# MLP scales spread by TensorE, another order of loads and steps, and xn added to unit 1's mixed tiles by accumulating DMAs

## The chip, the cores and the metric

One Trainium2 chip, 8 cores. Every core runs the same program on its own two of the 16 sequences and shares nothing with the others. The metric is device time in microseconds (us) of the slowest core. The kernel before takes 216.03 us, the median of 3 runs (215.63 to 216.22).

## The reference

```python
xn = layernorm(x)
out = x + attn(xn) + ffn(xn)
# attn (RWKV6 time mix; 16 heads of 16 channels):
xx = shift(xn) - xn
xxx = xn + xx * maa_x
m = tanh(xxx @ maa_w1)              # five blocks of 32 columns
xf = xn + xx * (maa_f + m_f @ maa_w2[f])      # f = w, k, v, r, g
r, k, v = xr @ W_r, xk @ W_k, xv @ W_v;  g = silu(xg @ W_g)
w = time_decay + tanh(xw @ decay_w1) @ decay_w2
y_t = r_t @ (S + u * k_t v_t^T);  S = S * exp(-exp(w_t)) + k_t v_t^T   # per token and head
attn = (groupnorm(y) * g) @ W_o
# ffn (int32 weights, a scale for each 128 rows and column):
w1 = (fc1_q - 128) * fc1_scales;  w2 = (fc2_q - 128) * fc2_scales
ffn = xn + 0.5 * (silu(layernorm(xn) @ w1 + b1) @ w2 + b2)
```

x is (16, 512, 256), the MLP is 256 to 1024 to 256, and the recurrence over the 512 tokens is computed in blocks of 8 tokens.

## The kernel before, in words

A core's 2 x 512 tokens are four units of 256 tokens, 0 to 3. Channels lie on the partitions, so a tile of a unit is 128 x 2 x 256. The order of work on each engine is written out by hand; engines meet at semaphores only, and each runs its list in order. Steps of unit n, named by their functions:

- `moments`, `layer_norms`, `normalise`, `xn_turn`, `xn`: LayerNorm statistics (VectorE), their power functions (GpSimd), scaled tokens (ScalarE), transposition (TensorE), copy to `xnT`. x comes in three loads: unit 0, unit 1, units 2 and 3 (`load_x(2)`, counted by `moments(2)`).
- `shift`, `mix_rank`, `rank`, `mixes`, `mix_g`, `mix`: xx, xxx, the low-rank product and tanh, five products into PSUM, and ScalarE's copy to `mixed[f]` with the bias maa_f. `scale_mix` multiplies by xx on VectorE. Then xn is added: for units 0 and 1 by VectorE (`add_early`), for 2 and 3 by an accumulating DMA that GpSimd issues (`add_xn`, L433). `mixed_up` (L324) is the wait of who reads it.
- `project` (v, k, r, g), `decay_rank`, `decay_out`, `decays`; `levels` (VectorE) makes decayed keys and receptances for blocks of 2, 4 and 8; `scores` (TensorE); `inside_first`, `inside_last` (VectorE) give the part of y from inside the blocks.
- `keys_by_token`, `values_by_token`, `rises` (128 small products), `odd_rises` (ScalarE), `even_rises`, `scan` (VectorE) give the state at each block's start; `times_r` in four parts g (VectorE, 2048 columns each) and `sum_y` (TensorE) turn it into y.
- `y_out`, `squares`, `group_var`, `inverse`, `deviation` (ScalarE, a square root), `group_rstd`, `group_norm`, `gate`, `output`: GroupNorm over heads, gate, and the output product, one unit late.
- `second_norm`, `z_turn`, `z`, `split_z`, `mlp_in` (four pairs of 12 products, fp32 as three rounded products), `mlp_silu`, then eight products per 128 tokens in `output_mlp` (L641).

After units 0 and 1 are started by hand, a loop s = 1, 2 does unit s's middle, unit s+1's front and unit s-1's end; a tail does unit 3. PSUM is a ring of 7 banks filled in the order of `tiles()`; before TensorE fills a bank, whoever reads the tile seven places earlier must be done (`bank_free`).

The weights: fc1_q (1 MB) and the scales, copied to all 128 partitions by a 1 MB load each, come from HBM. ScalarE subtracts 128 (`centre`, L954), VectorE multiplies (`scale_fc1`, L1124; `scale_fc2`, L1136), ScalarE rounds to `fc1_hi` (L1005), VectorE makes `fc1_lo` (`split_fc1`, L1130). The fc2 scales are loaded over fc1's buffer when that is free (L379).

Of the kernel before, what the change touches and what calls it, by code (L numbers as in the profile page):

```python
# [16 lines left out]
P = 128  # L17
# [40 lines left out]
BY_VECTOR = {*SCORES, *RISES, *OUTS, "var", "rstd"}  # L58


def tiles():

    def of(u, *names):
        return [(name, u) for name in names]

    last = UNITS - 1
    order = of(0, "xn", *RANKS) + of(1, "xn") + of(0, *MIXES[:-1], "v", "td", "mg", "k", "dw", "r")
    order += of(1, *RANKS) + of(0, "g") + of(1, *MIXES) + of(2, "xn") + of(0, *SCORES, "kt", "vt", "z")
    order += of(1, "v", "td") + of(0, *RISES) + of(1, "k", "dw", "r", "g") + of(2, *RANKS)
    order += of(0, *FCS) + of(1, "z", *SCORES)  # L70
    for s in range(1, last):
        n, q = s + 1, s - 1
        order += of(s, "kt", "vt") + of(q, "var") + of(n, *MIXES[:-1]) + of(s, FCS[0]) + of(n, "mg") + of(s, *RISES)
        order += of(s, *FCS[1:3])
        if n < last:
            order += of(n + 1, "xn")
        order += of(s, FCS[3]) + of(q, "rstd") + of(n, "v", "td", "k", "dw", "r", "g") + of(q, *OUTS) + of(n, "z")
# [4 lines left out]
    order += of(s, "kt", "vt") + of(q, "var") + of(s, FCS[0], *RISES, *FCS[1:]) + of(q, "rstd")  # L82
    return order + of(q, *OUTS) + of(s, "var", "rstd")
# [23 lines left out]
def time_mix_and_mlp(nc, x, vectors, time_maa_w1, time_maa_w2, decay_w1, decay_w2, w_proj, w_o,  # L107
                     fc1_q, fc1_s, fc2_q, fc2_s, fc2_b, out):
    ctx = ExitStack()
    with ctx:  # L110
# [223 lines left out]
        def _(sp):  # L334
# [13 lines left out]
            with nc.allow_non_contiguous_dma(reason="weights, once"):  # L348
# [40 lines left out]
        def _(pool):  # L389
# [9 lines left out]
            nc.gpsimd.memset(one[:], 1.0)  # L399
            nc.gpsimd.memset(eps_sb[:], EPS)  # L400
# [49 lines left out]
            for n in range(2, UNITS):  # L450
# [4 lines left out]
        def _(pe):  # L455
# [66 lines left out]
            def project(n, f, name):  # L522

                mixed_up(pe, n, f)
                if n == 0:
# [5 lines left out]
                    (w[:, c, half_w(a)], mixed[f][:, c]) for c in range(CT)])])  # L531

# [159 lines left out]
            mixes(0)  # L692
            project(0, V_, "v")
# [23 lines left out]
            mlp_in(0, 0)  # L717
            sum_y(0, 0)
            mlp_in(0, 2)
            sum_y(0, 1)  # L720
            mlp_in(0, 4)
            sum_y(0, 2)
            mlp_in(0, 6)
            sum_y(0, 3)
            z_turn(1)
            scores(1)
            for s in range(1, UNITS - 1):
# [3 lines left out]
                group_var(q)  # L731
                mixes(n)
                mlp_in(s, 0)
                mix_g(n)
                rises(s)
# [5 lines left out]
                group_rstd(q)  # L741
# [3 lines left out]
                project(n, K_, "k")  # L745
                decay_out(n)
# [38 lines left out]
        def _(act):  # L785
# [165 lines left out]
            def centre(loaded, count, weights, centred):  # L951

                act.wait_ge(loaded, count)
                activation(weights, weights.bitcast(I32), ACT.Copy, bias=-128.0).then_inc(centred, 1)  # L954

            def mlp_silu(u, f):
# [3 lines left out]
                if u == 1 and f == 0:  # L960
                    act.wait_ge(fc2_ready, 1)
# [31 lines left out]
            centre(fc1_loaded, 32, fc1, fc1_centred)  # L993
# [10 lines left out]
            act.wait_ge(fc1_scaled, 1)  # L1004
            activation(fc1_hi[:, :, :].rearrange("p a n -> p (a n)"), fc1, ACT.Copy).then_inc(fc1_rounded, 1)  # L1005
# [14 lines left out]
            centre(fc2_loaded, 16, fc2_sb[:, :, :].rearrange("p a n -> p (a n)"), fc2_centred)  # L1020
# [6 lines left out]
            squares(0)  # L1027
            z(1)
            for s in range(1, UNITS - 1):
                n, q = s + 1, s - 1  # L1030
                keys_by_token(s)
                values_by_token(s)
                for f in MIX_ORDER[:-1]:
# [11 lines left out]
                values(n)  # L1045
                decay_rank(n)
# [15 lines left out]
            deviation(u - 1)  # L1062
            odd_rises(u)
            grows(u)
            mlp_silu(u, 0)
# [3 lines left out]
            mlp_silu(u, 6)  # L1069
            residual(u - 1)  # L1070
# [6 lines left out]
        def _(dve):  # L1077
# [54 lines left out]
            def scale_fc2():  # L1132
                dve.wait_ge(fc2_centred, 1)
                dve.wait_ge(fc2_scales_loaded, 16)
                fc2 = fc2_sb[:, :, :].rearrange("p a n -> p (a n)")
                tt(fc2, fc2, sc2, ALU.mult).then_inc(fc2_ready, 1)  # L1136
# [231 lines left out]
            moments(1)  # L1368
            shift(0)
            mix_rank(0)  # L1370
            centre_wv()
            moments(2)
            for f in MIX_ORDER:
                scale_mix(0, f)
                add_early(0, f)
            shift(1)
            mix_rank(1)
            scale_fc1()
# [3 lines left out]
            add_early(1, V_)  # L1382
            scale_mix(1, W_)
            add_early(1, W_)
            split_fc1()
            inside_first(0)
            for f in MIX_ORDER[2:]:
                scale_mix(1, f)
                add_early(1, f)
# [3 lines left out]
            split_z(0)  # L1393
            shift(2)
            mix_rank(2)
            times_r(0, 0)
            times_r(0, 1)
            times_r(0, 2)
            levels(1)
            times_r(0, GROUPS - 1)  # L1400
            scale_fc2()
            carry_over(1)
            y_out(0)
            split_z(1)
            for s in range(1, UNITS - 1):
                n, q = s + 1, s - 1
                inside_first(s)
                inverse(q)
                inside_last(s)
                for f in MIX_ORDER:  # L1410
                    scale_mix(n, f)
                even_rises(s)
                scan(s)
                times_r(s, 0)
                times_r(s, 1)
                group_norm(q)
                times_r(s, 2)
                gate(q)
                times_r(s, 3)
                carry_over(s + 1)  # L1420
                if n + 1 < UNITS:
# [9 lines left out]
            inside_first(u)  # L1431
            inverse(q)
            inside_last(u)
            even_rises(u)
            scan(u)
            times_r(u, 0)
            group_norm(q)
            times_r(u, 1)
# [60 lines left out]
```

## Time and profile before

| what | value |
|---|---|
| median of 3 runs | 216.03 us |
| the profiled execution, its own time | 215.49 us |
| its span on the slowest core (core 2) | 213.7 us |
| spans of the 8 cores | 207.8 to 213.7 us |
| TensorE busy, granted clock over the span | 182.2 us, 0.936 |
| VectorE, ScalarE, GpSimd busy | 154.0, 124.6, 26.7 us |

Matmul time is counted in the busy time of TensorE whatever its clock; a granted clock of 1.00 is 2.4 GHz and 0.50 is 1.2 GHz. A timeline row gives the start, the duration (of a merged group, from its first start to its last end where the group is unbroken), the engine, the line, the operation with its tiles and shapes, how many, and in brackets the idle time ahead of it with what ended it. The 1.8 us between the profiled execution's own time and the span lie outside of the first and last instruction.

### The profile page before, as it was taken

The page shows a single profiled execution, that of the slowest core. Times are in us where ns is not written, and L with a number is a line of the kernel's source. Part 1 is how long each engine was busy: PE and PEld are TensorE (multiplying, and loading weights), DVE is VectorE, ACT ScalarE, POOL GpSimd, SP SyncE. Part 2 cuts the span into 40 slices and gives each one's busy share as a digit, 9 for nine tenths or more (in the row PEclk, how much of TensorE's full clock was granted, in tenths as well). Part 3 has the DMA queues.
Part 4 walks back from the last instruction along what each step waited for, and adds up shares of the span by engine and source line. Part 5 has one row for each costly group of instructions (what it writes and reads, how often), then busy time and mean ns, then how long its engine had stood idle before and what let it go on. Part 6 is the DMA issues. An engine that isn't in the chain of part 4 may idle for free. (4 is left out here: it accounts for less than half of the span.)

```text
span 213.7 us, 4042 instructions; the slowest of 8 cores (207.8 to 213.7 us)
## 1 busy us (share of the span) xinstructions
PE 182.2 (85%) x1602; PEld 135.8 (64%) x1602; DVE 154.0 (72%) x261; ACT 124.6 (58%) x239; POOL 26.7 (12%) x65
## 2 busy tenths in 40 slices
PE   7665999929769794988699999939899999699993
PEld 6334667717537653768367777738468878676882
DVE  3395499599999959606999928619998369994512
ACT  2337497995946376878278145993294179940400
POOL 2588100000000000632000000622000000000000
PEclk9978799996979999559999999997999999999999
DMA  4999500013000000292100010393000010000101
GB/s 94 242 344 308 156 5 0 2 55 144 0 3 0 0 3 0 43 157 34 20 0 2 3 49 2 53 147 52 0 0 0 0 52 3 3 0 0 51 2 49
DMA packets 8979, 11.09 MB, mean 52 GB/s; under 512 B 928, under 2 KB 8448, under 8 KB 8704
## 3 DMA queue, kind: packets, MB, share of 16 engines
q1 hardware_dynamic: 6240, 8.21, 12.5%
q0 software_dynamic: 2720, 2.62, 8.6%
q8 instruction: 13, 0.21, 0.5%
q14 instruction: 6, 0.05, 0.1%
HBM read 7.16 MB, written 1.05 MB: 38 GB/s over the span
## 5 line engine op out<-in xcount | busy, mean ns | idle before, releaser
L1290 DVE TENSOR_TENSOR z_buf<-start,rk 128x2048 f32<-128x2048 f32 x16 | 36.2, 2285 | 0.1
L641 PE MATMUL ring<-fc_sb,y 128*128 128x256 f32 x128 | 29.2, 381 | 0.0
L1167 DVE TENSOR_TENSOR mixed<-mixed,xx 128x512 f32<-128x512 f32 x20 | 13.4, 689 | 20.1 <-ACT mixed L843 20.1
L461 PE MATMUL ring<-hT_hi,fc_hi 128*128 128x256 f32 x64 | 21.5, 336 | 6.9 <-ACT y L965 6.9
L641 PEld LDWEIGHTS ring<-fc_sb,y 128*128 128x128 f32 x128 | 24.0, 190 | 3.9 <-issue 0.8
L433 POOL DMA_DIRECT2D mixed<-xnT x10 | 12.4, 1829 | 111.2 <-DVE mixed L1167 111.2
L461 PEld LDWEIGHTS ring<-hT_hi,fc_hi 128*128 128x128 f32 x64 | 14.1, 220 | 11.1 <-ACT y L965 8.8
L461 PE MATMUL ring<-hT_hi,fc_lo 128*128 128x256 f32 x64 | 20.0, 312 | 0.0
L612 PE MATMUL y_ps<-z_buf,gather 128*32 128x256 f32 x256 | 16.7, 384 | 3.8 <-DVE z_buf L1290 3.8
L461 PE MATMUL ring<-hT_lo,fc_hi 128*128 128x256 f32 x64 | 19.9, 311 | 0.0
L965 ACT ACTIVATE y<-ring,vec 128x256 f32<-128x256 f32 x32 | 13.2, 477 | 8.9 <-PE ring L461 8.8
L843 ACT ACTIVATE mixed<-ring,vec 128x256 f32<-128x256 f32 x40 | 15.4, 496 | 4.1 <-PE ring L502 3.4
L461 PE MATMUL ring<-xxx,w_sb 128*128 128x256 f32 (+1 forms) x32 | 9.6, 437 | 5.6 <-DVE xxx L1160 5.6
L461 PEld LDWEIGHTS ring<-hT_lo,fc_hi 128*128 128x128 f32 x64 | 14.1, 221 | 0.0
L461 PEld LDWEIGHTS ring<-hT_hi,fc_lo 128*128 128x128 f32 x64 | 14.0, 219 | 0.0
L612 PEld LDWEIGHTS y_ps<-z_buf,gather 128*32 128x32 f32 x256 | 6.9, 109 | 11.1 <-DVE z_buf L1290 4.9
L461 PE MATMUL ring<-mixed,wv_sb 128*128 128x256 f32 x32 | 9.0, 432 | 2.4 <-DVE mixed L1172 2.4
L461 PEld LDWEIGHTS ring<-xxx,w_sb 128*128 128x128 f32 (+1 forms) x32 | 4.5, 157 | 9.1 <-issue 4.7
L584 PE MATMUL ring<-vx,kt_sb 32*32 32x128 f32 x512 | 9.3, 342 | 1.1 <-DVE p L1231 0.7
L899 ACT ACTIVATE vx<-ring,here 128x512 f32<-128x512 f32 x16 | 9.8, 717 | 0.6 <-PE ring L567 0.6
L1280 DVE TENSOR_TENSOR_SCAN start<-grow,start 128x1056 f32<-128x1056 f32 x4 | 9.4, 2357 | 0.4
L584 PEld LDWEIGHTS ring<-vx,kt_sb 32*32 32x32 f32 x512 | 7.3, 117 | 3.4 <-ACT hT_hi L828 1.2
(148 smaller groups left out, 368.0 us busy)
## 6 DMA issues: line engine op xcount, KB each, us to landing
mixed<-xnT POOLq DMA_DIRECT2D x10, 256.0 KB, 5.9
y<-fc_s SPq DMA_DIRECT2D x2, 1024.0 KB, 8.8
y<-fc_q SPq DMA_DIRECT2D x1, 1024.0 KB, 9.9
fc_sb<-fc_q SPq DMA_DIRECT2D x1, 1024.0 KB, 11.8
out<-resid SPq DMA_DIRECT2D x3, 256.0 KB, 2.8
x_sb<-x SPq DMA_DIRECT2D x2, 256.0 KB, 4.6
x_sb<-x SPq DMA_DIRECT2D x1, 512.0 KB, 7.5
wv_sb<-W_v SPq DMA_DIRECT2D x1, 256.0 KB, 5.7
```

Source lines behind the costliest of these rows:

```text
L433: nc.gpsimd.dma_start(mixed[f][:, :, :], xnT[:, :, tok(n, 1)], accum_op=ALU.add).then_inc(mix_added[f], 16)
L461: last = nc.tensor.matmul(ring[0:rows, AT[name, u] % RING, part], w, m, start=start, stop=stop)
L584: last = nc.tensor.matmul(to, kt_sb[tokens, t, keys], vx[tokens, :, t, keys], start=True, stop=True)
L612: last = nc.tensor.matmul(y_ps[rows, g // 2], gather[:, k], z[:, i * 2 + lo, a], start=(k == 0), stop=(k == STRIPES - 1))
L641: nc.tensor.matmul(out, y1[q % 2][:, f, t * P:(t + 1) * P], fc2_sb[:, f], start=(f == 0), stop=False)
L843: last = activation(mixed[f][:, a], pair(TILE_OF[f], n)[:, a], ACT.Identity, bias=vec[:, k:k + 1])
L899: last = activation(vx[:, i].rearrange("p t c -> p (t c)"), bank("vt", u), ACT.Copy, scale=here[:, i:i + 1])
L965: last = activation(y1[u % 2][:, f + k], pair(f"fc{f}", u)[:, k], ACT.Silu, bias=vec[:, FC1B + f + k:FC1B + f + k + 1])
L1167: tt(m, m, xx[:, :, :], ALU.mult).then_inc(mix_scaled, 1)
L1280: nc.vector.tensor_tensor_scan(s, grow[:, :, :].rearrange("p l i -> p (l i)"), s, 0.0, ALU.mult, ALU.add).then_inc(scan_done, 1)
L1290: tt(z_of(u, g)[:, :, :, :], start[:, g * lanes:(g + 1) * lanes, 0:BLOCKS].unsqueeze(3).to_broadcast([P, lanes, BLOCKS, STEP]), rk[u % 2][ ...
```

## The change

- `load_x(1)` goes ahead of W_v; a new load `sc1_row` brings the fc1 scales as one row of 2048 into partition 0; fc1_q moves up behind W_k; `load_x(2)` moves to the end of the first group of loads. The 1 MB load of spread fc1 scales is gone. The fc2 scales get a buffer of their own (`sc2`) and are loaded with fc2_q.
- TensorE spreads the fc1 scales: four products of a column of ones (K = 1) with 512 columns, into four ring banks (`SCALES`), after `mixes(0)`. VectorE does (q - 128) * scale in one instruction, four for fc1 and one for fc2. Both `centre` steps are gone, and fc2's goes to iteration s = 1 of the loop.
- ScalarE's rounding (L1005) goes to where `centre` was, and `split_fc1` to where `scale_fc1` was.
- `add_early` is gone for unit 1; GpSimd issues `add_xn(1, f)`.
- VectorE: `shift(0)`, `mix_rank(0)` ahead of `moments(1)`; `inside_first(0)` nearer to `levels(0)`; `split_z(0)`, `shift(2)`, `mix_rank(2)` ahead of `inside_last(0)`; `split_z(1)` ahead of `times_r(0, 2)`; in the loop `inside_last` follows `inside_first`, `inverse` stands ahead of the last `scale_mix`, and `group_norm` and `gate` follow all four `times_r`.
- ScalarE, in the loop: `mlp_silu(s, 0)` and `mix(n, G_)` go ahead of `odd_rises`, `deviation(q)` goes behind `values(n)`; in the tail `deviation(2)` goes behind the last `mlp_silu`.
- TensorE: `group_var(q)` behind `mix_g(n)`, `group_rstd(q)` behind `project(n, K_)`; the last `sum_y` of unit 0 go behind `scores(1)`.

```diff
-    order = of(0, "xn", *RANKS) + of(1, "xn") + of(0, *MIXES[:-1], "v", "td", "mg", "k", "dw", "r")
+    order = of(0, "xn", *RANKS) + of(1, "xn") + of(0, *MIXES[:-1], *SCALES, "v", "td", "mg", "k", "dw", "r")
...
-            if n < 2:
-                eng.wait_ge(mix_ready, n * COUNT + order(f))
+            if n < 1:
+                eng.wait_ge(mix_ready, order(f))
             else:
-                eng.wait_ge(mix_added[f], (n - 1) * 16)
+                eng.wait_ge(mix_added[f], n * 16)
...
+                sp.dma_start(sc1_row, fc1_s.rearrange("a n -> (a n)").unsqueeze(0)).then_inc(scales_loaded, 16)
+                load_x(1)
                 sp.dma_start(wp_sb[0][:], rows(w_proj[0])).then_inc(proj_loaded[0], 16)
-                load_x(1)
-                load_x(2)
                 sp.dma_start(dw1_sb[:], rows(decay_w1)).then_inc(decay_loaded, 16)
                 sp.dma_start(dw2_sb[:], decay_w2).then_inc(decay_loaded, 16)
-                for n in range(1, 4):
+                sp.dma_start(wp_sb[1][:], rows(w_proj[1])).then_inc(proj_loaded[1], 16)
+                sp.dma_start(fc1.bitcast(I32).rearrange("p (a n) -> p a n", a=CT), rows(fc1_q)).then_inc(fc1_loaded, 16)
+                for n in range(2, 4):
                     sp.dma_start(wp_sb[n][:], rows(w_proj[n])).then_inc(proj_loaded[n], 16)
-                sp.dma_start(fc1.bitcast(I32).rearrange("p (a n) -> p a n", a=CT), rows(fc1_q)).then_inc(fc1_loaded, 16)
-                sp.dma_start(sc1, spread(fc1_s.rearrange("a n -> (a n)"))).then_inc(fc1_loaded, 16)
+                load_x(2)
...
+            def spread_scales():
+
+                pe.wait_ge(scales_loaded, 16)
+                pe.wait_ge(consts_ready, 1)
+                for k, name in enumerate(SCALES):
+                    fill(name, 0, [(slice(0, BANK), ones_row[:], sc1_row[:, k * BANK:(k + 1) * BANK], True, True)])
...
             def scale_fc1():
-                dve.wait_ge(fc1_centred, 1)
-                tt(fc1, fc1, sc1, ALU.mult).then_inc(fc1_scaled, 1)
+                dve.wait_ge(fc1_loaded, 16)
+                for k, name in enumerate(SCALES):
+                    dve.wait_ge(tile_filled, after(name, 0))
+                    w = fc1[:, k * BANK:(k + 1) * BANK]
+                    nc.vector.scalar_tensor_tensor(w, w.bitcast(I32), -128.0, bank(name, 0), ALU.add, ALU.mult
+                                                   ).then_inc(dve_drained, 1)
...
                 for f in MIX_ORDER[:-1]:
                     mix(n, f)
-                deviation(q)
+                mlp_silu(s, 0)
+                mix(n, G_)
                 odd_rises(s)
                 grows(s)
-                mlp_silu(s, 0)
-                mix(n, G_)
                 mlp_silu(s, 2)
                 mlp_silu(s, 4)
                 if n + 1 < UNITS:
                     xn(n + 1)
                 mlp_silu(s, 6)
                 values(n)
+                deviation(q)
                 decay_rank(n)
```

## Rows read from the trace of the kernel before

**Rows 1.** Waits of TensorE: waited for, us in total, times, longest.
```profile
PE ring L461 <- ACT y L965: 6.9, 3, 3.4
PE ring L461 <- DVE xxx L1160: 5.6, 2, 3.1
```

**Rows 2.** Timeline of TensorE: the starts that follow an idle stretch.
```profile
45.90 1.05 PE L461 MATMUL ring<-mixed,dw_sb 128*64 128x256 f32 x4 [3.09 <-DVE p L1225]
60.55 2.99 PE L461 MATMUL ring<-xxx,w_sb 128*128 128x256 f32 x8 [3.07 <-DVE xxx L1160]
83.95 1.15 PE L502 MATMUL ring<-m_sb,w_sb 32*128 32x256 f32 x16 [2.83 <-DVE p L1231]
105.34 1.07 PE L612 MATMUL y_ps<-z_buf,gather 128*32 128x256 f32 x16 [1.67 <-DVE z_buf L1290]
142.69 0.39 PE L461 MATMUL ring<-hT_hi,fc_hi 128*128 128x256 f32 x1 [3.45 <-ACT y L965]
150.99 1.07 PE L612 MATMUL y_ps<-z_buf,gather 128*32 128x256 f32 x16 [0.72 <-DVE z_buf L1290]
```

**Rows 3.** Granted clock: the core's mean, then two stretches (PEclk after the engines).
```profile
core 2: 213.7 us, clock 0.936
84.00:96.00 12.00, 11.25 (x172) 8.94 (x172) 4.97 (x12) 8.42 (x16) 5.12 (x4) 0.57 0.61 88
142.00:148.00 6.00, 5.31 (x29) 5.26 (x30) 4.51 (x10) 3.58 (x10) 1.20 (x1) 0.72 0.62 92
```

**Rows 4.** Timeline of VectorE, units 0 and 1.
```profile
18.52 0.72 DVE L1167 TENSOR_TENSOR mixed<-mixed,xx 128x512 f32<-128x512 f32 x1 [2.32 <-ACT mixed L843]
26.62 0.69 DVE L1167 TENSOR_TENSOR mixed<-mixed,xx 128x512 f32<-128x512 f32 x1 [2.68 <-ACT mixed L843]
42.53 2.29 DVE L1130 TENSOR_TENSOR fc_lo<-y,fc_hi 128x2048 fp32r<-128x2048 f32 x1 [2.36 <-ACT fc_hi L1005]
60.41 6.69 DVE L1290 TENSOR_TENSOR z_buf<-start,rk 128x2048 f32<-128x2048 f32 x3
72.75 2.28 DVE L1290 TENSOR_TENSOR z_buf<-start,rk 128x2048 f32<-128x2048 f32 x1
```

**Rows 5.** DMAs of SyncE: size and us from issue to landing, then two issues' starts.
```profile
x_sb<-x SPq DMA_DIRECT2D x1, 512.0 KB, 7.5
y<-fc_q SPq DMA_DIRECT2D x1, 1024.0 KB, 9.9
fc_sb<-fc_q SPq DMA_DIRECT2D x1, 1024.0 KB, 11.8
8.36 0.48 SPq L361 DMA_DIRECT2D y<-fc_q  x1
13.43 0.37 SPq L375 DMA_DIRECT2D fc_sb<-fc_q  x1
```

**Rows 6.** Accumulating DMAs of GpSimd: one issue, and the landing times of all ten.
```profile
98.75 1.20 POOL L433 DMA_DIRECT2D mixed<-xnT  x1 [6.08 <-DVE mixed L1167]
DMA to landing us min/median/max: 3.8/5.9/7.3
```

**Rows 7.** Stretches ahead of unit 1's split: us, PE, PEld, DVE, ACT, POOL busy, clock.
```profile
74.40:76.40 2.00, 1.31 (x19) 0.72 (x20) 2.00 (x2) 1.98 (x5) 0.00 (x0) 1.00 0.00 0
78.50:80.40 1.90, 1.90 (x17) 1.63 (x16) 0.00 (x0) 1.90 (x6) 0.00 (x0) 1.00 0.04 9
```

**Rows 8.** Timeline of ScalarE and VectorE in the middle of unit 2.
```profile
136.33 1.28 ACT L940 ACT_TABLE_LOAD   x1
144.01 2.15 DVE L1271 SCALAR_TENSOR_TENSOR start<-ring,parity,start 128x128 f32<-128x128 f32 x8
```

**Rows 9.** The tail: chain's table load, then timelines of ScalarE and TensorE.
```profile
181.64 1.28 ACT L965
184.38 1.71 ACT L948 ACTIVATE mixed<-g_sb,vec 128x256 f32<-128x256 f32 x4
185.36 0.38 PE L634 MATMUL ring<-ident,rstd_wide 128*128 128x128 f32 x2
```

More of the change, by code:

```diff
@@ L57 @@
 RISES = [f"rise{r}" for r in range(STRIPES)]
-BY_VECTOR = {*SCORES, *RISES, *OUTS, "var", "rstd"}
+SCALES = [f"scale{k}" for k in range(CT * F // BANK)]
+BY_VECTOR = {*SCALES, *SCORES, *RISES, *OUTS, "var", "rstd"}
 def tiles():
@@ L449, in _ @@
             layer_norms(2)
-            for n in range(2, UNITS):
+            for n in range(1, UNITS):
                 for f in MIX_ORDER:
@@ L717, in _ @@
             mlp_in(0, 0)
+            mlp_in(0, 2)
             sum_y(0, 0)
-            mlp_in(0, 2)
+            mlp_in(0, 4)
             sum_y(0, 1)
-            mlp_in(0, 4)
-            sum_y(0, 2)
             mlp_in(0, 6)
-            sum_y(0, 3)
             z_turn(1)
             scores(1)
+            sum_y(0, 2)
             for s in range(1, UNITS - 1):
@@ L730, in _ @@
                 values_by_token(s)
-                group_var(q)
+                if s == 1:
+                    sum_y(q, GROUPS - 1)
                 mixes(n)
@@ L745, in _ @@
                 project(n, K_, "k")
+                group_rstd(q)
                 decay_out(n)
@@ L992, in _ @@
             mix(0, G_)
-            centre(fc1_loaded, 32, fc1, fc1_centred)
+            drained(act, SCALES[-1], 0)
+            activation(fc1_hi[:, :, :].rearrange("p a n -> p (a n)"), fc1, ACT.Copy).then_inc(fc1_rounded, 1)
             keys(0)
@@ L1061, in _ @@
             values_by_token(u)
-            deviation(u - 1)
+            mlp_silu(u, 0)
             odd_rises(u)
             grows(u)
-            mlp_silu(u, 0)
             mlp_silu(u, 2)
@@ L1069, in _ @@
             mlp_silu(u, 6)
+            deviation(u - 1)
             residual(u - 1)
@@ L1367, in _ @@
             nc.vector.tensor_scalar(head_mean[:], head_mean[:], 1.0 / K, None, ALU.mult).then_inc(head_mean_ready, 1)
-            moments(1)
             shift(0)
             mix_rank(0)
+            moments(1)
             centre_wv()
             moments(2)
-            for f in MIX_ORDER:
+            for f in MIX_ORDER[:-1]:
                 scale_mix(0, f)
                 add_early(0, f)
+            scale_fc1()
+            scale_mix(0, G_)
+            add_early(0, G_)
             shift(1)
             mix_rank(1)
-            scale_fc1()
+            split_fc1()
             carry_over(0)
@@ L1388, in _ @@
                 scale_mix(1, f)
-                add_early(1, f)
+            split_z(0)
+            shift(2)
+            mix_rank(2)
             inside_last(0)
@@ L1392, in _ @@
             scan(0)
-            split_z(0)
-            shift(2)
-            mix_rank(2)
             times_r(0, 0)
             times_r(0, 1)
+            levels(1)
+            split_z(1)
             times_r(0, 2)
-            levels(1)
             times_r(0, GROUPS - 1)
-            scale_fc2()
             carry_over(1)
-            y_out(0)
-            split_z(1)
             for s in range(1, UNITS - 1):
@@ L1407, in _ @@
                 inside_first(s)
+                if s == 1:
+                    y_out(q)
+                inside_last(s)
+                for f in MIX_ORDER[:-1]:
+                    scale_mix(n, f)
                 inverse(q)
-                inside_last(s)
-                for f in MIX_ORDER:
-                    scale_mix(n, f)
+                scale_mix(n, G_)
                 even_rises(s)
                 scan(s)
-                times_r(s, 0)
-                times_r(s, 1)
+                for g in range(GROUPS):
+                    times_r(s, g)
                 group_norm(q)
-                times_r(s, 2)
                 gate(q)
-                times_r(s, 3)
                 carry_over(s + 1)
+                if s == 1:
+                    scale_fc2()
                 if n + 1 < UNITS:
@@ L1436, in _ @@
             times_r(u, 0)
+            times_r(u, 1)
             group_norm(q)
-            times_r(u, 1)
             gate(q)
```

46 lines of the change are left out of this document (17 added, 29 removed).

## The prediction

> **What bounds the kernel now.** I began with the busy shares: TensorE is busy for 182.2 of 213.7 us, VectorE for 154.0, so only TensorE is near its own bound, and the reader should ask of each stage when TensorE stands still and at what clock it runs. The waits of TensorE come next: the largest sum is for ScalarE's silu, then for VectorE's xxx [rows 1]. The timeline places them [rows 2]. Unit 0: 3.09 us before 45.90 and 3.07 before 60.55. Units 1 and 2: 2.83 before 83.95, 1.67 before 105.34, 3.45 before 142.69, 0.72 before 150.99. All idle stretches add up to 31.6 us. The second loss is the clock: a mean of 0.936 over 213.7 us is 13.7 us of work not done, 5.2 of them (0.43 x 12) in 84 to 96 and 1.7 (0.28 x 6) in 142 to 148 [rows 3]. Both stretches follow an idle of about 3 us, so an idle removed is often paid twice. Everywhere between 184 and 208 TensorE is full: the tail gains nothing unless it starts earlier.
>
> **The change, part by part.** I follow the new order against the old durations and compare at five marks.
>
> *Loads and unit 0's front, to the first scale_mix.* `shift(0)` need not wait for x of unit 1; it gains 1.4 us, but the normalisation of unit 1 then ends where it did, about 14.6, and `mixes(0)` queues behind its transposition: zero to 0.5 gained. The danger is `moments(2)`: it stands ahead of `scale_mix(0)` on VectorE and now needs the last load of the queue. Counted in bytes, 3.54 MB are issued up to and with it; in the old order the same 3.54 MB had landed with fc1_q at 8.36 + 9.9 = 18.3 [rows 5]. So x(2) lands at 18.3 instead of 4.2 + 7.5 = 11.7; its statistics take 1.8 us; `scale_mix(0, V)` starts at 20.1 instead of 18.52 [rows 4]: 1.6 later. Bounds: 0 if it lands by 16.7, and 9.5 if it lands with fc2_q, at 13.43 + 11.8 = 25.2 and a little after.
> The Trainium skill ("DMA: Bandwidth & Descriptors", "Queues, rings and completion order") says that each DMA engine takes the descriptors of a ring in order, though completions may cross. By it x(2) cannot be held up by what is issued after it, which gives the 18.3 and not the 26.
>
> *The scales.* The four products (K = 1, 512 columns) run beside TensorE's wait for `scale_mix`. No row has the shape; an fp32 product of 256 columns is spaced by 0.24 us, so 0.5 each and 2.0 together at 2.4 GHz, 4 at 1.2; below, 0.3 as for 32-row products. TensorE has 3 us free here (18.5 to 21.5), so I take 2.0, hidden; uncovered, it costs 2. On VectorE the four 512-column instructions cost 0.69 each, as other 128x512 operations [rows 4], 2.7 in all, and fill the hole of 2.68 us ahead of 26.62 [rows 4]. `split_fc1` (2.29) takes the slot of `scale_fc1` (2.29). ScalarE's rounding takes the slot of `centre`, but starts only when the last scale is drained, 28.1. So keys and receptances come 1.7 later than before and `levels(0)` ends at 39.2 instead of 37.5. What goes away behind it: VectorE's wait of 2.36 and split of 2.29 at 42.53 [rows 4], ScalarE's 1.98 at 40.5.
>
> *Unit 1's xn by DMA.* VectorE loses five 0.69 us additions, about 3.2 us with overlap. TensorE gains a wait: `project(1, V)` was ready at 40.85; now V is scaled at 39.9, and an add issued alone lands 3.8 us later, a queued one up to 7.3 [rows 6]. Behind it in TensorE's list stand `decay_rank(1)`, `rises(0)`, k, r and g. With 4.1 for the first, v runs at 44.3, td at 46.2, the rises at 47.2 (before 47.7), k at 49.2 (its add lands by 48.5), g ends at 56.1 instead of 57.5. The wait thus mostly replaces the 3.09 us before 45.90 [rows 2]; 7.3 for the first would cost 3 more.
>
> *Units 0 and 1's middle.* Since `mix_rank(2)` is ahead of `inside_last(0)`, xxx(2) is there at 49.3 and TensorE goes from g straight on: the 3.07 before 60.55 vanishes. VectorE: even rises from 51.4, scan, two `times_r` to 60.5 (before 65.0), `levels(1)`, which took 72.75 - 67.10 = 5.65 [rows 4], to 66.2. TensorE: rank(2), four `mlp_in` of 1.6, two `sum_y` of 1.0, to 66.5. Now `split_z(1)` is in front of `times_r(0, 2)` and is late: ScalarE must still do a silu (0.8), then `normalise(3)`, wo and b2 (2.0) and the four z copies (1.9) [rows 7], so the split starts at 70.9, VectorE idles 4.7 and TensorE, in `sum_y(0, 2)`, as long. Two `times_r` of 2.28 [rows 4] to 76.1, then `inside_first(1)` frees the bank for `mixes(2)` at 78.0 instead of 83.95: **6.0 gained**.
>
> *Unit 1 in the loop.* In the old order ScalarE put a table load, the root, odd rises, grow and another load between the mixes and `mlp_silu(s, 0)`, `mix(n, G)`. In the new one G follows at once. `squares(0)` holds the mixes to 80.6; they end at 83.6, rises then run to 86.5 at half clock, even rises, scan and a first `times_r` end at 93.8 instead of 105.3. But TensorE becomes the limit: mlp pairs 1 to 3 at half clock end at 93.8, v and td at 96.7, `sum_y(1, 0)` starts then instead of 105.34 [rows 2]: **8.7 gained so far** (11.3 at full clock). From here to `scores(2)` TensorE was full and stays so; fc2's scaling (2.3 on VectorE, instead of 2.29 earlier) has 5 us of room ahead of `output(0, 0)`.
>
> *Unit 2 in the loop.* Mixes end at 136.3 in the old time; silu and G, 1.5; `rises` wait for the banks till 136.3 and end at 138.2, so even rises start at 138.6 instead of 144.01 [rows 8], and the idle 3.45 and 0.72 of TensorE with the 1.7 of clock go. `sum_y(2, 0)` is at 145.7 in place of 150.99 [rows 2]: **5.3 gained**. The root and its two loads, 3 us, now stand between `values(n)` and `decay_rank(n)`: hidden, as tanh is wanted 3.3 us later (dw); uncovered they cost at most 3.0 a unit.
>
> *The tail.* Here the same move hurts. The load of 1.28 ahead of a silu (181.64 [rows 9]) goes, but `group_rstd(2)` waits for `deviation(2)`, now behind all silus and the gate's 1.71 [rows 9]. ScalarE: grow ends at 181.6, silu 0.75, gate 1.7, two silus 1.5, load 1.28, root 0.42: 187.25, against 185.36 [rows 9]. TensorE has nothing between 183.5 and then: **1.9 lost**, and after idles of that length the clock fell each time [rows 2, 3], **1.7 more**; bounds 1.9 to 4.
> ScalarE resumes 0.02 us behind a table load in every one of these rows (181.64 + 1.28, next at 182.94). The Trainium skill ("ScalarE: Activation LUTs", "What ACT_TABLE_LOAD costs") adds a drain of 1.38 us to each load; if that stood in front of the root, the tail would lose 1.4 more. The trace speaks against it.
>
> **Sum.** -8.7 - 5.3 + 3.6 + 0.2 (`group_rstd` now inside the full part) = -10.2. The profiled execution took 215.5 itself, 0.5 under the median of the runs, so 205.3 there and **205.8** as a median. Check by TensorE's account: idle 31.6 falls to 24.1, work grows by 2.0, half clock falls from 13.7 to between 6.4 and 10: -9 to -13.
>
> **The rivals.**
> 1. *The clock does not come back.* New idles of 3 us (18.5), 4.7 (69) and 3.7 (183.5) each start a stretch at 1.2 GHz, and the low-activity rises keep it. For it: 84 to 96. Against: fewer idles. Then only idle less scales is gained, 5.5: 210.5.
> 2. *Full clock from unit 1 on*: 11.3 for 8.7 and no fall in the tail: 201.5. For it: 148 to 208 at 1.00 throughout. Against: the 4.7 us hole.
> 3. *x(2) comes with the late loads*, at 26.2: 7.9 later than in the sum, with nothing behind to absorb it: 213.7. Against it, small loads overtook large ones, not the reverse.
> 4. *Slower: unit 1's adds starve beside a busy VectorE.* VectorE has no gap between 47.2 and 60.5. If GpSimd's issues of K, R and G got through only in its gaps, K would land at 64.6, not 48.5; k, r, g, rank(2), the MLP and z(1) follow with no slack: +15.4, 221. It decides from K at 59 (+10.2). Against it, the add issued at 98.75 took 1.20 us beside a working VectorE and landed after 3.9, within [rows 6]. The Trainium skill ("SBUF — State Buffer", the "DVE blocks DMA" trap) describes such starvation, for VectorE's two-port modes.
>
> **How the numbers follow.** The sum's case 0.45 (203 to 208.5), rival 1 0.25, rival 2 0.14, rival 3 0.08, rival 4 0.04, and 0.04 for gains lost in waits that I have not seen (half of it no gain at all). About 0.3% is what a measurement of this kernel can tell from no change. Rivals 1 and 2 and the sum are faster, 3 mostly: faster 0.94, same 0.01, slower 0.05 (rival 4 and a hundredth of the rest). The range 200.5 to 212.5 takes in rivals 1 and 2 and leaves 3 and 4 out.
>
> **What would show it.** Right: the first `scale_mix` near 20.1; no idle of VectorE before `inside_first(0)`; TensorE idle about 5 us for `times_r(0, 2)` near 70; `mixes(2)` near 78; `sum_y(1, 0)` near 97; no idle in unit 2's middle; and an idle ahead of `group_rstd(2)`. Wrong: x(2) landing after 20, an add of unit 1 taking over 8 us, TensorE waiting in the loop for tanh or for unit 1's adds.

## The result, and the profile of the changed kernel

The change makes the kernel faster: 207.5 us, the median of 4 runs (205.96 to 207.88), against 215.91 for the kernel before beside it. The ratio is 0.9565, with a 95% interval of 0.9489 to 0.9642: it is that of the executions in which neither die (a group of four cores) ran at a lower clock, here 206.5 us in the mean with a fifth run of 204.95, while one die did in the profiled execution and in all of the changed kernels in the first and the third group below, for which the median core of the other die is given. The profiled execution took 207.67 us itself, 7.8 less than the one before, with a span of 205.9 on the slowest core (core 3). Forecast were 205.8 and 10.2 less.

First the busy shares (busy time, share of the span, instructions), then the waits of TensorE (us in total, times, longest), which answer to [rows 1].

```profile
PE 183.2 (89%) x1610; PEld 136.8 (66%) x1610; DVE 151.8 (74%) x259; ACT 115.8 (56%) x233; POOL 33.7 (16%) x71
```

```profile
PE y_ps L619 <- DVE z_buf L1294: 5.0, 1, 5.0
PE ring L641 <- ACT rstd_wide L949: 3.5, 1, 3.5
PE ring L461 <- DVE mixed L1176: 3.3, 1, 3.3
...
PE ring L461 <- DMA mixed<-xnT: 1.7, 1, 1.7
```

The waits for silu and for xxx that led [rows 1] are gone (xxx has 1.1 left). The two largest now are new ones, and the change made both: `split_z(1)` ahead of `times_r(0, 2)`, and `deviation(2)` behind the silus. The timeline of TensorE says where they stand; it answers to [rows 2] and, from 175.11 on, to [rows 9].

```profile
15.48 3.59 PE L461 MATMUL ring<-y,ones_row 1*128 1x512 f32 x8
22.34 3.78 PE L461 MATMUL ring<-mixed,wv_sb 128*128 128x256 f32 x8 [3.27 <-DVE mixed L1176]
45.38 1.99 PE L461 MATMUL ring<-mixed,wv_sb 128*128 128x256 f32 x8 [1.68 <-DMA mixed<-xnT]
74.50 1.93 PE L619 MATMUL y_ps<-z_buf,gather 128*32 128x256 f32 x16 [4.96 <-DVE z_buf L1294]
79.55 1.15 PE L502 MATMUL ring<-m_sb,w_sb 32*128 32x256 f32 x16
96.89 1.07 PE L619 MATMUL y_ps<-z_buf,gather 128*32 128x256 f32 x16
128.25 2.42 PE L591 MATMUL ring<-vx,kt_sb 32*32 32x128 f32 x128 [0.77 <-ACT mixed L852]
138.66 1.07 PE L619 MATMUL y_ps<-z_buf,gather 128*32 128x256 f32 x16
175.11 0.69 PE L641 MATMUL ring<-ident,rstd_wide 128*128 128x128 f32 x2 [3.54 <-ACT rstd_wide L949]
175.59 5.94 PE L648 MATMUL ring<-fc_sb,y 128*128 128x256 f32 x16
181.46 1.93 PE L619 MATMUL y_ps<-z_buf,gather 128*32 128x256 f32 x32
200.20 0.38 PE L641 MATMUL ring<-ident,rstd_wide 128*128 128x128 f32 x2
```

In it: `mixes(2)` at 79.55, 4.4 earlier than in [rows 2]; `sum_y(1, 0)` at 96.89, 8.45 earlier; `sum_y(2, 0)` at 138.66, 12.33 earlier. Then the lead shrinks: `group_rstd(2)` at 175.11 is 10.25 earlier, and behind it 16 products of `output_mlp` take 5.94 us. The granted clock, in the column behind GpSimd's, answers to [rows 3].

```profile
84.00:96.00 12.00, 11.71 (x181) 10.53 (x181) 10.36 (x16) 7.61 (x19) 5.56 (x5) 0.72 0.78 112
128.00:134.00 6.00, 5.75 (x149) 5.27 (x150) 4.83 (x14) 4.98 (x12) 5.08 (x5) 0.72 1.00 143
174.00:182.00 8.00, 6.89 (x30) 5.28 (x34) 6.50 (x7) 3.02 (x6) 0.00 (x0) 0.61 0.01 2
```

The mean is 0.934, as before: the half clock has moved, not gone. 84 to 96 is better (0.72 for 0.57), the middle of unit 2 has the same 0.72 as [rows 3], and 174 to 182, full before, now loses 0.39 x 8 = 3.1 us of work.

VectorE's timeline, then ScalarE's in the tail (they answer to [rows 4] and [rows 9]):

```profile
19.14 1.41 DVE L1085 BATCH_NORM_STATS2 x_stats<-x_sb 128x6 f32<-128x256 f32 x4 [5.58 <-DMA x_sb<-x]
...
20.88 0.66 DVE L1171 TENSOR_TENSOR mixed<-mixed,xx 128x512 f32<-128x512 f32 x1
...
71.56 0.69 DVE L1121 TENSOR_TENSOR hT_lo<-hT,hT_hi 128x512 fp32r<-128x512 f32 x1 [4.35 <-ACT hT_hi L837]
```

```profile
173.34 1.28 ACT L949 ACT_TABLE_LOAD   x1
174.64 0.42 ACT L949 ACTIVATE rstd_wide<-var_inv 128x256 f32<-128x256 f32 x1
```

SyncE's load of x(2), with its us from issue (at 8.28) to landing, and GpSimd's first two adds of unit 1 in its timeline ([rows 5, 6]):

```profile
x_sb<-x SPq DMA_DIRECT2D x1, 512.0 KB, 10.8
```

```profile
41.19 2.65 POOL L433 DMA_DIRECT2D mixed<-xnT  x2 [13.35 <-DVE mixed L1171]
```

x(2) lands at 19.1, VectorE stands for it 5.58 us, and the scaling of V starts at 20.88. The split that was put ahead of `times_r(0, 2)` waits 4.35 us for ScalarE's rounded copy of z. In the tail the table load and the root are the last things before TensorE may go on.

### The profile page after: what moved, and what is told of

The parts are those of the page before. It is cut to its first block, busy times and chain, and to the rows that moved or that the text cites. A ratio compares the mean times of both kernels' runs of the same rounds, so it can differ in the third digit from the quotient of the medians.

```text
span 205.9 us, 4056 instructions; the slowest of 8 cores (200.4 to 205.9 us)
## 1 busy us (share of the span) xinstructions
PE 183.2 (89%) x1610; PEld 136.8 (66%) x1610; DVE 151.8 (74%) x259; ACT 115.8 (56%) x233; POOL 33.7 (16%) x71
## 4 chain that ended last, share of the span: by engine, by line
PE 65%; ACT 12%; DMA 7%; DVE 7%; issue 4%; SPq 3%; DVEq 0%; ACTq 0%
PE ring L461 27%; PE ring L648 15%; PE y_ps L619 8%; DMA x_sb<-x 5%; PE ring L591 4%; PE ring L654 4%; ACT mixed L852 3%; ACT vx L908 3%; PE ring L550 2%; DMA mixed<-xnT 2%; PE ring L574 1%; ACT y L967 1%; PE ring L561 1%; DVE z_buf L1294 1%; DVE mixed L1171 1%
## 5 line engine op out<-in xcount | busy, mean ns | idle before, releaser
L433 POOL DMA_DIRECT2D mixed<-xnT x15 | 18.6, 1928 | 86.6 <-DVE mixed L1171 86.6
L648 PE MATMUL ring<-fc_sb,y 128*128 128x256 f32 x128 | 31.5, 403 | 0.0
L648 PEld LDWEIGHTS ring<-fc_sb,y 128*128 128x128 f32 x128 | 25.7, 203 | 4.7 <-issue 0.8
L619 PE MATMUL y_ps<-z_buf,gather 128*32 128x256 f32 x256 | 17.6, 400 | 5.0 <-DVE z_buf L1294 5.0
L461 PE MATMUL ring<-hT_hi,fc_hi 128*128 128x256 f32 x64 | 20.4, 318 | 0.0
L461 PE MATMUL ring<-hT_hi,fc_lo 128*128 128x256 f32 x64 | 19.1, 299 | 0.0
L806 ACT ACTIVATE xn_tok<-x_sb,ln 128x256 f32<-128x256 f32 x8 | 4.4, 596 | 13.0 <-POOL ln L422 13.0
L461 PEld LDWEIGHTS ring<-mixed,wv_sb 128*128 128x128 f32 x32 | 6.9, 225 | 7.0 <-DVE mixed L1176 4.1
L1121 DVE TENSOR_TENSOR hT_lo<-hT,hT_hi 128x512 fp32r<-128x512 f32 x4 | 2.8, 692 | 10.2 <-ACT hT_hi L837 10.2
L1275 DVE SCALAR_TENSOR_TENSOR start<-ring,parity,start 128x128 f32<-128x128 f32 x32 | 8.6, 342 | 2.0 <-ACT start L924 1.9
## 6 DMA issues: line engine op xcount, KB each, us to landing
fc_sb<-fc_q SPq DMA_DIRECT2D x1, 1024.0 KB, 11.2
```

Of the source, the lines that this page charges most:

```text
L433: nc.gpsimd.dma_start(mixed[f][:, :, :], xnT[:, :, tok(n, 1)], accum_op=ALU.add).then_inc(mix_added[f], 16)
L461: last = nc.tensor.matmul(ring[0:rows, AT[name, u] % RING, part], w, m, start=start, stop=stop)
L619: last = nc.tensor.matmul(y_ps[rows, g // 2], gather[:, k], z[:, i * 2 + lo, a], start=(k == 0), stop=(k == STRIPES - 1))
L648: nc.tensor.matmul(out, y1[q % 2][:, f, t * P:(t + 1) * P], fc2_sb[:, f], start=(f == 0), stop=False)
L1275: last = nc.vector.scalar_tensor_tensor(s, own[:, :, t], parity[:, 0:1], s, ALU.mult, ALU.add)
```

## The experiments

A time of the first or the third group is the span of a median core, and not the time of the slowest core as elsewhere. In these terms the changed kernel has 202.9 us at its first timing and 202.9 and 203.6 (one for each die) in the second group, and the kernel before 211.5, 213.8 and 211.6 in the three groups. The changed kernel itself was not run in the first and the third group, so their gains are differences between groups, and one below 2 us settles nothing by itself. If the pair of the second group (213.8 and 202.9) is the yardstick, each gain of the first group is 2.3 us smaller than stated. The comparison inside one group is that of `c1_all` with `c0_after`, and it speaks for the gains as stated: 11.8 us for the three edits together, where their sum is 11.9.

**First group: each suspected loss taken out alone.** The theory was that the gain of the early part is real and is given back at two waits of the change's own making. TensorE's wait in the tail first (`e1_tail`):

```diff
-            group_rstd(u - 1)
             output_mlp(u - 1, 0)
+            group_rstd(u - 1)
```

> The changed kernel with one swap in the tail: TensorE runs output_mlp(2, 0) ahead of group_rstd(2). Theory: the idle of 3.5 us ahead of group_rstd(2) and the half clock behind it cost together 4.2 us; the 16 products fill the hole, the clock stays, so the time falls by 3.7 to 4.2 us and TensorE has no idle over 1 us between the last mlp_in and the end of unit 2's output. Rival: the wait only moves, because group_norm and gate on VectorE then hold output_mix(2, 0): a fall of 0 to 2 us.

Measured: 198.6 us, 4.3 less. TensorE's timeline of core 5:

```profile
171.91 3.62 PE L648 MATMUL ring<-fc_sb,y 128*128 128x256 f32 x16
175.62 0.44 PE L641 MATMUL ring<-ident,rstd_wide 128*128 128x128 f32 x2
...
178.91 1.13 PE L654 MATMUL ring<-wo_sb,y_sb 128*128 128x256 f32 x4 [0.63 <-DVE y_sb L1341]
```

The same 16 products, which took 5.94 behind the hole on core 3 of the changed kernel and 5.31 on its core 5, take 3.62 in it, and the hole is gone, for a new wait of 0.63. So the wait and its clock together cost about 4 us.

The split moved back (`e3_split`):

```diff
             levels(1)
-            split_z(1)
             times_r(0, 2)
             times_r(0, GROUPS - 1)
+            split_z(1)
```

> The changed kernel with split_z(1) behind times_r(0, 3) on VectorE instead of ahead of times_r(0, 2). Theory: the idle of TensorE of 4.96 us ahead of sum_y(0, 2) and of VectorE of 4.35 us are this one wait; times_r(0, 2) starts at 67.2 instead of 72.2, mixes(2) about 4.5 us earlier, less half clock around 74 to 78 (1.6 us): the time falls by 4 to 6 us. Rival: ScalarE's list (z(1), then values_by_token, squares, the mixes) sets mixes(2) and what follows, and under 2 us are left.

Measured: 198.1 us, 4.8 less, close to the whole 4.96 of TensorE's idle. This rests on the times, as the profile kept for this run has two cores at 342 us. That the wait goes with the edit is seen in the trace of `c1_all` below, which contains it and has no wait over 2.1 us. The split has nothing to win where it stood: its data come 4.35 us late.

x(2) ahead of fc1_q in the queue (`e2_x2`):

```diff
                 sp.dma_start(wp_sb[1][:], rows(w_proj[1])).then_inc(proj_loaded[1], 16)
+                load_x(2)
...
                 for n in range(2, 4):
                     sp.dma_start(wp_sb[n][:], rows(w_proj[n])).then_inc(proj_loaded[n], 16)
-                load_x(2)
```

> The changed kernel with load_x(2) ahead of the fc1_q load instead of last. Theory: x of units 2 and 3 lands by 14 us, scale_mix(0, V) starts near 16.6 instead of 20.88, less half clock at 20 to 26: mixes(2) 4 to 5 us earlier and the time falls by 4 to 5 us. Rival: fc1_q, which now lands some 1.6 us later (about 17.5), or the adds of unit 1 by DMA take over, and the fall is under 2 us.

Measured: 200.1 us, 2.8 less, where more was expected. VectorE did gain it: its statistics start at 15.31 and the scaling of V at 17.05, 3.8 earlier. TensorE (core 5) could not follow:

```profile
15.96 4.35 PE L461 MATMUL ring<-y,ones_row 1*128 1x512 f32 x8
20.25 3.78 PE L461 MATMUL ring<-mixed,wv_sb 128*128 128x256 f32 x8
```

Two stretches of the same core (busy times, then the granted clock):

```profile
18.00:20.00 2.00, 2.00 (x4) 0.39 (x2) 1.97 (x4) 1.29 (x5) 1.92 (x3) 0.67 1.07 316
20.00:24.00 4.00, 4.00 (x10) 2.56 (x9) 3.93 (x7) 0.98 (x2) 3.61 (x7) 0.50 0.92 283
```

The V product starts directly behind the scale products, with no idle: these are now what it waits for. And it takes 3.78 us where the same product takes 1.99 at full clock (at 45.38 above). The clock fell here although TensorE had not stood still since 14.40. It fell on six of the eight cores; on cores 1 and 7 it was 1.00 up to 24.

The clock by itself: passes on an idle tile put into the hole of the tail (`e6_clock`), later fewer of them (`e7_fill`, third group):

```diff
+            keep_clock(y_ps[:, 0], 12)
             group_rstd(u - 1)
             output_mlp(u - 1, 0)
```

> The changed kernel with 12 more products of no use on TensorE ahead of group_rstd(2), some 3.0 us at full clock inside its idle of 3.54 us; they are extra work, the wait for the root stays. Theory (the clock falls because TensorE stands still): output_mlp(2, 0) takes 3.6 us instead of 5.9, and the time falls by 2.3 us. Rival (the half clock there has another cause, or the extra products delay the rest): no change, or up to 0.5 us slower.

Measured: 202.8 us, no gain, a miss. Its timeline:

```profile
168.89 5.34 PE L689 MATMUL y_ps<-fc_sb 128*128 128x256 f32 x24
...
174.28 3.62 PE L648 MATMUL ring<-fc_sb,y 128*128 128x256 f32 x16
```

With 7 calls in place of 12 (`e7_fill`):

> The changed kernel with 7 products of no use ahead of group_rstd(2), where the earlier filling had 12: 24 passes took 5.34 us there and overran the hole of 3.5, 14 take 3.1 and fit. The wait for the root stays. Theory (standing still brings the clock down): output_mlp(2, 0) takes 3.62 us on every core instead of 5.3 to 5.9 on six of eight, and the time falls by 1.7 to 2.3 us. Rival: no change.

```profile
169.61 3.19 PE L689 MATMUL y_ps<-fc_sb 128*128 128x256 f32 x14
173.30 0.44 PE L641 MATMUL ring<-ident,rstd_wide 128*128 128x128 f32 x2 [0.51 <-ACT rstd_wide L950]
173.58 3.62 PE L648 MATMUL ring<-fc_sb,y 128*128 128x256 f32 x16
```

A call is an fp32 product and makes two passes. With 12 calls the clock is kept (3.62 in place of 5.3 to 5.9), but 5.34 us of filling overrun a hole of 3.5 by 1.8, and what the clock gives back is lost again. With 7 they take 3.19, leave 0.51 of idle, and the kernel has 201.2 us. The gain of 1.7 is within what lies between groups. What decides is the duration of the 16 products: 3.62 on all four cores of the die in both runs, where the changed kernel has it on two cores of eight in its first profile and on three of eight in that of `c0_after`.

**Second group: what brings the gain, and how much is left.** The kernel before with nothing but the loop's new order on TensorE, VectorE and ScalarE (`e4_loop`); the same moves on all three, here ScalarE's:

```diff
-                deviation(q)
+                mlp_silu(s, 0)
+                mix(n, G_)
                 odd_rises(s)
                 grows(s)
-                mlp_silu(s, 0)
-                mix(n, G_)
...
                 values(n)
+                deviation(q)
                 decay_rank(n)
```

> The kernel before with the loop's new order alone (ScalarE: silu(s, 0) and mix(n, G) ahead of odd_rises, deviation behind values; TensorE: group_var and group_rstd later; VectorE: inverse, group_norm and gate later). Theory: unit 1 in the loop gains 3 to 4 us (from mixes(2) to sum_y(1, 0) 17.3 us instead of 21.4) and unit 2 gains 4, so 7 to 8 us below the kernel before, nearly the whole difference of the two kernels; then the new front (4.4 us) and the new tail (minus 4.3) cancel. Rival: the loop's order gains only behind the new front: under 5 us.

Measured: 207.83 us, ratio 0.9566 (0.9481 to 0.965). The whole change in the same group (`c0_after`):

> The changed kernel itself, as the control of this group: the same ratio to the kernel before as in its first measurement, 0.957 within 0.008.

Measured: 207.13 us, ratio 0.9542 (0.9424 to 0.966): the two can't be told apart. The loop's order alone gives as much as the whole change. Starts of five marks in TensorE's timeline (`sum_y(1, 0)`, `sum_y(2, 0)`, `group_rstd(2)`, the first `sum_y` of unit 3, `group_rstd(3)`) in `e4_loop`, and then the two marks of the kernel before that do not stand in [rows 2, 9]:

```profile
100.67 1.07 PE L612 MATMUL y_ps<-z_buf,gather 128*32 128x256 f32 x16
143.61 1.07 PE L612 MATMUL y_ps<-z_buf,gather 128*32 128x256 f32 x16
178.23 0.38 PE L634 MATMUL ring<-ident,rstd_wide 128*128 128x128 f32 x2
182.00 1.93 PE L612 MATMUL y_ps<-z_buf,gather 128*32 128x256 f32 x32
200.74 0.38 PE L634 MATMUL ring<-ident,rstd_wide 128*128 128x128 f32 x2
```

```profile
189.13 1.93 PE L612 MATMUL y_ps<-z_buf,gather 128*32 128x256 f32 x32
207.87 0.38 PE L634 MATMUL ring<-ident,rstd_wide 128*128 128x128 f32 x2
```

| us ahead of the kernel before at | 1 | 2 | 3 | 4 | 5 |
|---|---|---|---|---|---|
| the loop's order alone | 4.7 | 7.4 | 7.1 | 7.1 | 7.1 |
| the whole change | 8.5 | 12.3 | 10.3 | 7.7 | 7.7 |
| the loop's order alone, median of the 8 cores | 6.3 | 9.8 | 9.6 | 9.6 | 9.6 |
| the whole change, median of the 8 cores | 7.0 | 11.9 | 9.9 | 8.5 | 8.5 |
| the same in `c0_after`, median of the 8 cores | 7.0 | 11.6 | 9.6 | 8.3 | 8.3 |

The marks and the first two rows of the table are those of the slowest core of each profile, on which the rest of the change (loads, scales, adds, unit 0's order) is worth 4.9 us at the second mark, and the tail takes 2.1 of them in the wait for the root and 2.6 at half clock. A part of this is which core was slowest: core 3 of `e4_loop` is 4 us behind the median of its cores at the first mark. By the medians the rest of the change is worth 2 us at the second mark, and the tail takes 3.3, two thirds of it in the wait. Either way what the rest gains, the tail loses; by the medians it loses a little more. The device times (207.83 and 207.13) do not separate the two kernels.

Unit 1's xn added by VectorE again (`e5_add`):

```diff
             scale_mix(1, V_)
+            add_early(1, V_)
             scale_mix(1, W_)
+            add_early(1, W_)
             inside_first(0)
             for f in MIX_ORDER[2:]:
                 scale_mix(1, f)
+                add_early(1, f)
```

> The changed kernel with xn added to unit 1's mixed tiles by VectorE again (five additions of 0.69 us, no DMA for unit 1). Theory: project(1, V) no longer waits 1.7 us, but VectorE's list is 3.2 us longer ahead of split_z(0) and even_rises(0), of which 1.9 fall into its wait for z(0): 0 to 2 us slower. Rival: as TensorE carries the chain through k, r, g, rank(2) and the MLP to z(1) (the chain of waits names it), the DMA's wait of 1.7 us is what counts, and the time falls by 1 to 2 us.

Measured: 206.04 us, ratio 0.9492 (0.9406 to 0.9578); the median cores are 202.7 and 203.1 against 202.9 and 203.6. The wait for the DMA is gone, and one of 1.4 us for VectorE's rises stands in its place; `sum_y(1, 0)` starts at 96.28. No gain of the adds by DMA is seen here. Whether they cost up to a microsecond the intervals do not say.

The three repairs together (`c1_all`: the edits of `e1_tail`, `e2_x2` and `e3_split`):

> The changed kernel with three edits together: output_mlp(2, 0) ahead of group_rstd(2), load_x(2) ahead of fc1_q, split_z(1) behind times_r(0, 3). Theory: the three waits are in three places in a row and add up: about 4 (tail), 5 (split) and 2.5 (load of x) us, 10 to 12 us below the changed kernel, 195 to 198. Rival: the gain of the early x is absorbed by the adds of unit 1 or by ScalarE's list, once the other is gone, and 7 to 9 us are left.

Measured: **195.31 us**, ratio 0.8992 (0.8917 to 0.9066) to the kernel before: it beats both kernels, the changed one by 11.8 us, and the three alone add up to 11.9. Its busy shares, and what TensorE (core 5) still waits for:

```profile
PE 180.2 (93%) x1610; PEld 134.0 (69%) x1610; DVE 151.3 (78%) x259; ACT 115.6 (60%) x233; POOL 33.9 (18%) x71
...
PE ring L477 <- ACT xn_tok L806: 3.1, 2, 2.1
PE ring L461 <- DMA mixed<-xnT: 1.7, 1, 1.7
```

TensorE's idle is down to 13.0 us of 193.2, and no wait is longer than 2.1.

**Third group: more from the tail and the front.** `deviation(2)` earlier instead of filling the hole (`e8_dev`), from behind the last silu to here:

```diff
             mlp_silu(u, 0)
+            deviation(u - 1)
             odd_rises(u)
             grows(u)
```

> The changed kernel with deviation(2) in the tail directly behind mlp_silu(3, 0), ahead of odd_rises(3), near its old place. Theory: moving it behind all silus is what the tail lost; group_rstd(2) follows the last mlp_in without idle, odd_rises start 0.6 us later, which VectorE's slack takes: 3.5 to 4 us faster than the changed kernel. Rival: the two table loads, now again ahead of the even rises and silus, hold times_r(3, g) and so sum_y(3, g): under 2 us.

Measured: 200.4 us, 2.5 less, between the two theories. TensorE, core 1:

```profile
169.85 0.38 PE L641 MATMUL ring<-ident,rstd_wide 128*128 128x128 f32 x2
170.07 3.62 PE L648 MATMUL ring<-fc_sb,y 128*128 128x256 f32 x16
...
175.92 1.07 PE L619 MATMUL y_ps<-z_buf,gather 128*32 128x256 f32 x16 [1.13 <-DVE z_buf L1294]
177.62 1.13 PE L654 MATMUL ring<-wo_sb,y_sb 128*128 128x256 f32 x4 [0.63 <-DVE y_sb L1341]
```

The root is in time and the clock stays. But the unit's states then come later (ScalarE does the root and two table loads first), and two waits for VectorE of 1.13 and 0.63 stand there. `e1_tail`, 1.8 us faster, has the one of 0.63 too, but not the one of 1.13; the rest of the 1.8 is within what lies between groups.

The three repairs with VectorE's adds (`c2_add`):

> The three edits together (tail swap, early x, late split_z(1)) and unit 1's xn added by VectorE again. Theory: with those three waits gone TensorE still waits 1.7 us for the DMA ahead of project(1, V), and adding by VectorE takes it away: 0.5 to 1.5 us faster than the three edits alone (195.3). Rival: VectorE is now fuller around 40 to 60 us and its 3.2 us more come out: up to 2 us slower.

Measured: 192.6 us on the median core, against 191.4 and 192.2 of `c1_all` on another chip: inconclusive, no gain shown. Waits of 1.8 (rises) and 1.9 (`z_buf`) stand in place of the DMA's 1.7.

The three repairs with the scale products one step later, behind `decay_rank(0)`, and their banks with them (`c3_spread`):

```diff
             mixes(0)
-            spread_scales()
             project(0, V_, "v")
             decay_rank(0)
+            spread_scales()
```

> The three edits together, with the four scale products behind decay_rank(0) instead of behind mixes(0). With x early, TensorE has no idle left ahead of project(0, V) and the four products (3.6 us at full clock, in the sum 2.0 and hidden) delay it; during and behind them the granted clock was 0.5. Theory: project(0, V) starts at 18.5 instead of 20.6 and runs at full clock, but the 3.6 us then stand ahead of mix_g(0) and k: 0 to 1.5 us faster than 195.3. Rival: the scales come too late for fc1's rounding and ScalarE's keys: 0 to 2 us slower.

Measured: 196.4 us on the median core, 4 to 5 more than `c1_all`; both theories missed. TensorE, core 1:

```profile
18.03 2.99 PE L461 MATMUL ring<-mixed,wv_sb 128*128 128x256 f32 x8 [2.37 <-DVE mixed L1176]
22.61 4.16 PE L461 MATMUL ring<-y,ones_row 1*128 1x512 f32 x8
...
28.40 3.78 PE L461 MATMUL ring<-mixed,wk_sb 128*128 128x256 f32 x8
...
26.00:32.00 6.00, 6.00 (x13) 3.56 (x12) 3.40 (x7) 2.64 (x3) 0.00 (x0) 0.50 0.04 11
```

V comes 2.5 earlier than on core 5 of `c1_all`, but an idle of 2.37 is back ahead of it and the clock is 0.50 from 19 to 22, so V takes 2.99. The scale products hold everything behind them as before, and the stretch after them runs at half clock from 26 to 32, on all four cores of the die. `mixes(2)` is at 75.95 for 72.48, `sum_y(1, 0)` at 91.08 for 89.11. A fall of the clock with or behind the products of one row, TensorE busy, is now seen in two places; what makes up the rest of the 4 to 5 us stays open.

## Why the prediction was right, and where it missed

The direction, the bound (TensorE's idle and clock) and the two new waits were right, and the time lies in the range. The sum was 2.4 us too large. By its own terms, at the marks of the two slowest cores (core 2 before, core 3 after):

- **Up to `sum_y(1, 0)`**: 8.7 forecast, 8.45 measured. On the way, x(2) landed at 19.1 (18.3), `scale_mix(0, V)` ran at 20.88 (20.1), `split_z(1)` at 71.56 (70.9), TensorE stood 4.96 (about 5), `mixes(2)` was at 79.55 (78.0). The step that failed is the cost of the scales: "0.5 each and 2.0 together" took a spacing of 0.24 for a product, but it is that of one pass, and each fp32 product makes two. Eight passes of 0.45 are 3.6, at a granted clock of 1.00. It cost nothing because x(2) was later still; `e2_x2` shows the price when it is not. That 8.45 comes so near to 8.7 is luck in part, for two misses cancel in it. At `mixes(2)` 4.4 were gained for 6.0 forecast. From there to `sum_y(1, 0)` TensorE took 17.3 us for 18.7: the half clock, forecast to last up to 93.8, was over by 92 (0.50 in 88 to 90, 0.62 in 90 to 92, 1.00 in 92 to 94).
- **The first v of unit 1**: its add landed 4.1 us after issue, as forecast, and v ran at 45.38 (44.3). TensorE waited 1.68 for it, where the forecast's own numbers leave some 3.5 (ready at 40.85, v at 44.3). Rival 4 (adds starving beside a busy VectorE) did not come: the first two adds were issued while VectorE worked, three more from 45.37 on, none held up a product but the first, and k started at 50.14 (49.2). It was a mild test, as VectorE was not busy throughout but stood idle for 1.87 us of the three issues' 3.67:

```profile
48.14 0.69 DVE L1121 TENSOR_TENSOR hT_lo<-hT,hT_hi 128x512 fp32r<-128x512 f32 x1 [1.87 <-ACT hT_hi L837]
```

The Trainium skill ("SBUF — State Buffer", the "DVE blocks DMA" trap) describes such starvation for two-port modes of VectorE; no run here shows it for these fp32 additions and products.
- **Unit 2**: 5.3 forecast, 12.33 - 8.45 = 3.9 measured. The failed step is "the 1.7 of clock go". The idle of 3.45 went, but 0.77 stayed ahead of the rises at 128.25, and 128 to 134 has the 0.72 of [rows 3]: 0.28 x 6 = 1.7 us of work. But this is so on cores 3 and 7 alone. On the other six the clock was 1.00 in 128 to 134, and from `mixes(3)` to `sum_y(2, 0)` they took 14.9 us for 16.0: there the step held, and 5.0 were gained. So 1.1 of the 1.4 missed are the clock of this core. What brings it down the runs do not say: the idle of 0.77 and the 128 small products are the same on all eight.
- **The tail**: 3.6 + 0.2 forecast, 4.7 measured. The wait was right: 1.9 with the 0.2 of `group_rstd` itself, against 12.33 - 10.25 = 2.1. The term that was mis-sized is the clock, 1.7, which measured 2.6: 175.11 to 181.46 is 6.35 us, and 185.36 to 189.13 was 3.77 before. On five other cores it was the 1.7 of the forecast (5.31 for 3.62), and on cores 6 and 7 nothing. `e7_fill` and `e1_tail` tie it to the hole. The 16 products on core 6, behind the same hole:

```profile
172.48 3.62 PE L648 MATMUL ring<-fc_sb,y 128*128 128x256 f32 x16
```

The three misses, 0.3 + 1.4 + 0.9, add up to 2.6, and between the two profiled executions 7.8 were gained for 10.2. Of the 2.6, 2.0 (1.1 and 0.9) are one error: the sum treats a fall of the clock as a fixed price of an idle, read from one core, and the same program shows it at full price on some cores and at none on others. The slowest core, which sets the time, is one of those that pay.

The Trainium skill's drain of 1.38 us behind a table load ("ScalarE: Activation LUTs", "What ACT_TABLE_LOAD costs") is not there: 173.34 + 1.28 = 174.62, and the root starts at 174.64. The Trainium skill's rule that each DMA engine takes a ring's descriptors in order ("DMA: Bandwidth & Descriptors", "Queues, rings and completion order") agrees: x(2), last of its group, landed at 19.1, ahead of fc2_q, issued at 11.61 and landed 11.2 later. Rival 3 (x(2) with the late loads) fell with this landing, and rivals 1 and 2 by the clock, which came back in part: of the 5.2 us lost in 84 to 96, 3.4 (0.28 x 12) were left.

What I did not see is the balance of the parts. I priced the loop's order and the front together, up to one mark. Apart, what the front gains (4.9 us on the slowest cores, 2 by the medians) and what the tail loses (4.7 and 3.3) about cancel, so that the loads, scales and adds, as they were, could have been left out (`e4_loop`), or the ill-placed waits repaired (`c1_all`).

## What to carry to other kernels

When an instruction is moved up in an engine's list, ask when its own input comes: a split that was over 4 us early in the list was a hole of 5 us for TensorE here, and the remedy was to let work that is ready pass it, which was one moved line each time. Price every idle of TensorE with the clock behind it, as a range and not as a number: behind the same 3.5 us it cost nothing, 1.7 or 2.6 here, by core. Compare the median of the cores beside the slowest one before giving a difference to a part of the change. Run the parts of a mixed change alone: the total of 8 us hid a part that gave all of it, and two others that about cancelled.

## What I had not expected of the hardware

- The clock fell while TensorE worked without a gap, with or behind the products of one row. In `e2_x2` (core 5) it went from 1.00 (15 to 17 us) to 0.67 (18 to 20) and 0.50 (20 to 24), and in `c3_spread` to 0.50 for 26 to 32. In the changed kernel core 1 had 0.52 from 18 to 19, before the products' end; core 3 had 1.00 through them and 0.50 from 20 on, when TensorE stood idle. A busy TensorE is no proof of full clock. That the rows are the cause was not isolated: two of the eight cores of `e2_x2` kept 1.00, and idles of about 1 us stand ahead of the stretch (0.93 before 14.40).
- The same hole of 3.5 us had more than one price. It stood ahead of `group_rstd(2)` on all eight cores (3.51 to 3.54); the 16 products behind it took 5.31 us on five of them, 5.94 on core 3, and 3.62, full clock, on cores 6 and 7. In `c0_after`, with holes of 3.51 to 3.55, it was 3.62 on three cores, 5.3 on four and 6.17 on one.
